# Who computes the denominators, the third transposes and the normalisation in a second attention

## What was changed

The sum of tile 0's exponentials moves from GpSimd to one VectorE reduction. The normalisation of tiles 6 to 15 moves from VectorE to GpSimd, after the sums of the tile three before. On TensorE the third group of transposes stands between the projection of the queries and that of the output, which becomes a function of its own (in steps 2 to 9 the transposes of the late tile stand there too); ScalarE evicts that third group ahead of the queries.

```diff
@@ GpSimd
-            for t in range(T - 1):
+            def normed_columns(t):
+
+                tile = tile_of(0, t)
+                pool.wait_ge(q["a_tx"], t - 1)
+                pool.wait_ge(q["a_xn"], t)
+                pool.wait_ge(q["rstd_done"], 7 + (t - 4) // 4)
+                nc.gpsimd.tensor_scalar(xn[t % 2], xs[:, tile, :], mv[:, tile, 0:1], rstd[:, tile:tile + 1],
+                                        ALU.subtract, ALU.mult).then_inc(q["a_xn"], 1)
+
+            for t in range(1, T - 1):
                 denominators(t)
+                if 3 <= t <= T - 4:
+                    normed_columns(t + 3)
                 if t in (4, 8, 13):
                     reciprocal_roots({4: 7, 8: 8, 13: 9}[t])
@@ TensorE
-            def queries(i, k, x=True, a=True):
+            def queries(i, k, last=False):
 
                 n = 2 * i + k
                 pe.wait_ge(q["a_xt"], n + 1)
-                if x:
-                    for o in range(2):
-                        for m in range(KD):
-                            last = mm(ps[:, 7, P * o:P * o + P], wq1s[:, m, P * o:P * o + P], xa[:, m, :],
-                                      m == 0, m == KD - 1)
-                if a:
-                    pe.wait_ge(q["a_att"], n - 2)
+                for o in range(2):
                     for m in range(KD):
-                        last = mm(ps[:, 7, D:2 * D], xa[:, KD + m, :], wo1s[:, m, :], m == 0, m == KD - 1)
-                last.then_inc(q["a_qm"], 1)
+                        done = mm(ps[:, 7, P * o:P * o + P], wq1s[:, m, P * o:P * o + P], xa[:, m, :],
+                                  m == 0, m == KD - 1)
+                if last:
+                    done.then_inc(q["a_qm"], 1)
+
+            def projection(i, k):
+
+                n = 2 * i + k
+                pe.wait_ge(q["a_xt"], n + 1)
+                pe.wait_ge(q["a_att"], n - 2)
+                for m in range(KD):
+                    done = mm(ps[:, 7, D:2 * D], xa[:, KD + m, :], wo1s[:, m, :], m == 0, m == KD - 1)
+                done.then_inc(q["a_qm"], 1)
@@ TensorE, step1
-                if nxt or p2:
-                    queries(i, k + 1, nxt, p2)
+                if nxt:
+                    queries(i, k + 1)
                 if p1:
                     trans_p(i, k - 1, "a", "_exp", (2,))
+                if p2:
+                    projection(i, k + 1)
+                if p1:
                     pv1(i, k - 1)
@@ TensorE, steps 2 to 9
                 to_row(*LATE_ROWS[n - 2], 4 + n % 2)
                 trans_p(0, n - 1, "a", "_exp", (2,))
+                projection(0, n + 1)
                 pv1(0, n - 1)
@@ ScalarE, step1
                     ev_pt(i, k - 1, "a", (0, 1))
+                if p1:
+                    ev_pt(i, k - 1, "a", (2,))
                 if nxt:
                     ev_q(i, k + 1)
-                if p1:
-                    ev_pt(i, k - 1, "a", (2,))
@@ VectorE, step1 and ahead of it
-            def step1(i, k, nxt=True, last=False):
+            def step1(i, k, last=False):
                 recip1(i, k - 2)
                 soft(i, k, "a", lambda: att1(i, k - 2))
-                if nxt:
-                    xn0(i, k + 2, "a")
                 res1(i, k - 2, last)
...
             soft(0, 1, "a")
+            dve.wait_ge(q["a_exp"], 1)
+            v.tensor_reduce(den[:], sc[0].rearrange("p (h t) -> p h t", h=H), AX.X, ALU.add).then_inc(q["a_den"], 1)
             xn0(0, 3, "a")
@@ VectorE, steps 2 to 9
                 res1(0, n - 2)
-                if norms is not None:
-                    dve.wait_ge(q["rstd_done"], norms + 1)
-                xn0(0, n + 2, "a")
+                if n < 4:
+                    xn0(0, n + 2, "a")
                 norm_stats(tile_of(0, n - 2))
```

More of the change, by code:

```diff
@@ L1026, in _ @@
             net4(5, (6, 5))
-            queries(0, 0, a=False)
+            queries(0, 0, last=True)
             scores1(0, 0)
@@ L1031, in _ @@
             keep_warm(1, 6)
-            queries(0, 1, a=False)
+            queries(0, 1, last=True)
             pe.wait_ge(q["f_tanh"], 12)
@@ L1040, in _ @@
             trans_p(0, 0, "a", "_exp", (0, 1))
-            queries(1, 0, a=False)
+            queries(1, 0, last=True)
             trans_p(0, 0, "a", "_exp", (2,))
@@ L1088, in _ @@
             trans_p(TB - 1, 1, "a", "_exp", (1, 2))
-            queries(TB - 1, 3, x=False)
+            projection(TB - 1, 3)
             pv1(TB - 1, 1)
@@ L1096, in _ @@
             router_xt(1, 2)
-            queries(TB - 1, 4, x=False)
+            projection(TB - 1, 4)
             def s_up(o, f, parts_of=range(2)):
@@ L2227, in _ @@
             res1(5, -2)
-            dve.wait_ge(q["rstd_done"], 9)
-            xn0(5, 2, "a")
             norm_stats(tile_of(5, -2))
@@ L2235, in _ @@
             tiles_of = [[t + j for t in GROUPS[2 * n:2 * n + 2] for j in range(4)] for n in range(2)]
-            step1(TB - 1, 0, nxt=False)
+            step1(TB - 1, 0)
             recip1(TB - 1, -1)
```

## The computation

```python
x = x + tanh(g_xattn[0]) * L0_xattn(layernorm(x), ctx, ctx, mask, ...)
x = x + tanh(g_ffn[0]) * L0_ffn(layernorm(x), ...)      # gated network, 3 cycles
x = x + tanh(g_xattn[1]) * L1_xattn(ctx, layernorm(x), mask, ...)   # here
x = x + tanh(g_ffn[1]) * L1_ffn(layernorm(x), ...)      # experts, top 2 of 8

def L1_xattn(src, tgt, mask, Wq, Wk, Wv, Wo):
    q, k, v = tgt @ Wq.T, src @ Wk.T, src @ Wv.T        # in 16 heads of 16
    scores = where(mask, einsum('bhtd,bhsd->bhts', q, k) / sqrt(16), -inf)
    out = einsum('bhts,bhsd->bhtd', softmax(scores), v)
    return out.reshape(b, t, d) @ Wo.T
```

## Where the time went without the edit

| what | before |
|---|---|
| time, median of 3 runs | 693.76 us (691.56 to 695.01) |
| profiled execution, its own time | 690.65 us |
| span of that execution | 688.7 us |
| TensorE busy with matmuls | 654.9 us, 95% of the span |
| VectorE busy | 395.2 us, 57% |
| ScalarE busy | 300.3 us, 44% |
| GpSimd busy | 196.6 us, 29% |
| TensorE's share of the chain that ended last | 45% |
| mean granted clock of TensorE | 0.992 |

### Its profile

How to read it: one execution, slowest core, us unless ns; L and a number is a source line. 1 busy time by engine, 2 the same in 40 slices (tenths; PEclk the granted TensorE clock), 3 DMA queues, 4 the chain that set the end, 5 groups by cost and what they waited for, 6 DMA issues and landing times.

```text
span 688.7 us, 12339 instructions
## 1 busy us (share of the span) xinstructions
PE 654.9 (95%) x4078; PEld 443.1 (64%) x4079; DVE 395.2 (57%) x988; ACT 300.3 (44%) x569; POOL 196.6 (29%) x223
## 2 busy tenths in 40 slices
PE   8999999999999999859999799999999999999994
PEld 7777777777764343547778645666655876777773
DVE  4688877788833435849888848322344444444431
ACT  3555435434545556536656533111243444444530
POOL 3100000000000001776666400664023233434334
PEclk9999999999999999989999999999999999999998
DMA  9771000000024000000058100332562666667553
GB/s 296 199 242 35 1 0 0 0 0 0 1 92 153 0 2 8 0 2 2 2 190 300 65 29 0 121 120 86 156 178 46 173 178 175 175 175 175 152 116 39
DMA packets 54109, 63.50 MB, mean 92 GB/s; under 512 B 11394, under 2 KB 38100, under 8 KB 54066
## 3 DMA queue, kind: packets, MB, share of 16 engines
q1 hardware_dynamic: 46146, 52.68, 23.5%
q0 software_dynamic: 7920, 10.27, 8.9%
HBM read 46.12 MB, written 16.65 MB: 91 GB/s over the span
## 4 chain that ended last, share of the span: by engine, by line
PE 45%; POOL 2%; DVE 1%; issue 1%; ACT 1%; POOLq 0%; ACTq 0%; DVEq 0%
PE ps L623 41%; PE ps L626 4%; POOL masks L560 1%; POOL out_rows L581 0%; POOL masks L557 0%; POOLq L155 0%; POOL rstd L520 0%; POOL masks L558 0%; ACT work L1466 0%; ACT late L1389 0%; DVE x_rows L2187 0%; DVE x_rows L2161 0%; ACT masks L1389 0%; DVE stats L1859 0%; DVE work L2178 0%
## 5 line engine op out<-in xcount | busy, mean ns | idle before, releaser
L623 PE MATMUL ps<-middle,work 128*128 128x256 f32 (+5 forms) x856 | 173.4, 411 | 1.2 <-ACT work L1389 0.8
L1389 ACT ACTIVATE work<-ps 128x512 f32<-128x512 f32 (+3 forms) x189 | 79.3, 461 | 150.5 <-PE ps L626 129.8
L623 PEld LDWEIGHTS ps<-middle,work 128*128 128x128 f32 (+1 forms) x856 | 113.2, 163 | 49.0 <-issue 30.2
L581 POOL DMA_INDIRECT out_rows<-masks x43 | 67.9, 1578 | 142.2 <-DMA out_rows<-masks 59.5
L623 PE MATMUL ps<-work,late 128*32 128x128 f32 (+2 forms) x928 | 102.9, 312 | 0.2
L623 PEld LDWEIGHTS ps<-work,late 128*32 128x32 f32 (+1 forms) x928 | 82.0, 146 | 21.2 <-issue 9.9
L626 PE MATMUL ps<-consts_sb,work 128*128 128x128 f32 (+1 forms) x520 | 76.5, 277 | 1.9 <-DVE work L1862 1.9
L623 PE MATMUL ps<-early,late 128*128 128x512 f32 (+2 forms) x192 | 77.8, 608 | 0.3 <-ACT early L1539 0.3
L623 PE MATMUL ps<-late,work 32*128 32x154 f32 (+2 forms) x528 | 75.0, 395 | 2.1 <-DVE work L2178 2.1
L626 PEld LDWEIGHTS ps<-consts_sb,work 128*128 128x128 f32 (+1 forms) x520 | 61.8, 142 | 18.2 <-issue 10.8
L520 POOL TENSOR_TENSOR rstd<-var_eps,minus_half 128x4 f32<-128x4 f32 (+1 forms) x11 | 14.3, 1304 | 199.3 <-DVE var_eps L1874 199.2
(11 more groups left out here) (253 smaller groups left out, 874.3 us busy)
## 6 DMA issues: line engine op xcount, KB each, us to landing
late<-in_w SPq DMA_DIRECT2D x36, 512.0 KB, 4.4
early<-in_w SPq DMA_DIRECT2D x16, 512.0 KB, 11.0
expert_rows<-work SPq DMA_DIRECT2D x34, 130.0 KB, 2.8
work<-expert_rows SPq DMA_DIRECT2D x34, 130.0 KB, 3.0
middle<-in_w SPq DMA_DIRECT2D x8, 512.0 KB, 8.3
out_rows<-x_rows SPq DMA_DIRECT2D x4, 512.0 KB, 3.0
x_rows<-in_x SPq DMA_DIRECT2D x2, 768.0 KB, 11.2
late<-in_ws SPq DMA_DIRECT2D x3, 512.0 KB, 4.0
```

The costliest lines, as they stand in the source:

```text
L581: pool.indirect_dma_start(out[:, :], bass.IndirectOffsetOnAxis(ap=index, axis=0), rows, None, compute_op=ALU.add).then_inc(q["e_add"], 16)
L623: return nc.tensor.matmul(o, l, r, start=start, stop=stop, **kw)
L1389: return nc.scalar.activation(o, i, ACT.Copy)
```

## A guess before measuring

The prediction took TensorE to set the pace in the second attention, except where denominators come late. Gains of 6.4 + 2.5 + 0.3 = 9.2 us led to a forecast of 684.5 us, between 680.5 and 689.

## On the chip

Run time went down by 1.3%.

| kernel | median | lowest to highest | runs |
|---|---|---|---|
| before | 693.55 us | 691.56 to 695.01 | 4 |
| changed | 683.91 us | 683.66 to 684.71 | 4 |

The changed kernel takes 0.9865 of the time before (95% interval 0.9839 to 0.9891); by the medians it takes 9.64 us less. The spans of the two traces therefore differ by 6.1 us only (688.7 and 682.6 us), and what follows reads places and waits from the traces and the size of the gain from the medians.

What follows compares the result with a forecast made beforehand.

Steps and rivals of the forecast that it cites:

- First term: Second attention, wait for tile 0's denominators: summed on VectorE, TensorE restarts near 296.5 instead of 302.9, 6.4 us gained.
- Second term: Second attention, normalisation off VectorE from tile 6 on: most of 4.0 us of late-reciprocal waits should return, 2.5 us.
- Third term: Third transposes ahead of the projection: value product waits 0.1 us a step less; 0.5 us at most, 0.3 in the sum.
- The rival: GpSimd becomes the pace: normalisation 1.3 us, exponential later, ten steps lose about 1.2 us each, 697 us; slower given 0.03.

## Looking back

### Why the prediction was right

The prediction was 684.5 us, in a range of 680.5 to 689, and faster with 0.87. Measured were 683.91 us. The cause that it put first is the cause, but the sizes of its three terms were off in ways that cancel, so it is in part luck that the total came within 0.6 us.

**Main cause: TensorE's wait for the first tile's denominators.** Before, GpSimd began the sums of tile 0 only when its last update of the gated network was done, at 297.74 us, and TensorE stood still for 7.73 us; VectorE, too, was idle there, for 8.18 us. With the sum of tile 0 moved to VectorE and nothing else changed, the kernel took 684.54 us against 694.13 before, 9.6 us less by these medians and 8.1 us (5.6 to 10.7) by the ratio of 0.9883, where the whole change brings 9.64 by its medians; with the whole change but that sum left on GpSimd, the wait was 7.78 us again and the time 690.92 us.

**First term, 6.4 us forecast from that wait: right in kind, too small.** The prediction had TensorE restart near 296.5 us. In the trace it restarted at 295.93 instead of 302.91, 6.98 us earlier. It let two smaller items cancel: the slow transposes behind the wait, and the next wait, for tile 1's sums. They did not quite. From the restart to the next step's first operation, the scores, TensorE took 4.57 us instead of 5.94, 1.37 us gained, because its granted clock, at a mean of 0.85 in 300 to 320 us before, stayed at 1.00; the wait for tile 1 was 1.08 us and made that step 0.72 us longer than before. 6.98 + 1.37 - 0.72 = 7.6 us, and in the trace of the kernel with that sum alone the lead is 7.6 us from the step behind on to the end of the attention and into the stage that follows. Of the 1.2 us that the prediction lacked, 0.6 are the earlier restart and 0.65 are the clock, less the next wait. In two further traces, of the changed kernel and of one with the old order of the transposes in its last two steps, that wait was 0.29 us only, and the lead behind it 7.95 and 8.56 us.

The medians say 9.6 us for this part, 2 us more than its trace; the ratio says 8.1 us, and its interval holds both. The profiled execution of before was one of its quickest (690.65 us, mean granted clock 0.992); in 17 runs of before the median clock was 0.986, in six with the sum on VectorE alone 0.995. Timed runs leave no timeline, so it is argued and not shown that what the times give beyond the trace is TensorE at its lower clock.

VectorE's sum took 1.43 us with GpSimd in the middle of its updates. The Trainium skill, "SBUF — State Buffer", section "Who interferes with whom", says that a VectorE reduction doesn't contend with GpSimd for the port pair that the two share, while a `tensor_scalar` can. The trace agrees on both: the reduction took 1.43 us beside GpSimd's updates, as 15 others of its size do without them in the kernel before (1.435 us on average), and a normalisation on VectorE, a `tensor_scalar`, that began just behind a GpSimd addition took 1.37 us, against 0.41 without.

**Second term, 2.5 us forecast from the normalisation: the step that failed.** The prediction gave a normalisation 0.4 to 0.77 us on GpSimd, by a 512-wide operation that takes 0.768 us there. It took 1.224 us for 256 columns, three times the 0.408 us of VectorE. With 4.3 us of sums GpSimd's list is then 5.52 us long, nearly as long as the last steps (5.6 us). In two steps GpSimd also makes the reciprocal square roots of later tiles' variances, 1.03 us each, and waits 0.9 to 1.0 us for the variances first; the prediction's list left that out. Against the kernel with the sum alone, one that also has the normalisation on GpSimd shows a net gain of 0.9 us: TensorE's waits for the widened reciprocals fell by 2.0 us, as forecast in kind and near its 2.5, because VectorE reaches its reciprocal sooner; and in the steps behind those roots TensorE waited 0.58 us, twice, for GpSimd's normalisation. Times alone don't resolve so small a gain (685.75 us with the normalisation back on VectorE, 684.06 for the changed kernel in another set of runs).

The Trainium skill, "GPSIMD Engine Reference", section "Engine selection", calls GpSimd roughly line-rate on operations with one input. The 1.224 against 0.408 us here don't agree, and the measurement decides.

**Third term, 0.3 us forecast from the third transposes: not found in the time.** With the transposes back in the old place the kernel took 684.27 us, with them 683.91 and 684.06. The value product did get shorter (1.08 instead of 1.33 us in the late steps), and the traces are 0.25 to 0.3 us ahead at the scores of the last tile. But ScalarE evicts the queries later, VectorE's residual waits for that, and so the last variances, the last roots and the sums of the second to last tile come later: TensorE's wait for these sums grew from 1.69 to 2.17 us, and to 1.68 again with the old order in the last two steps only. In the traces the clock also fell behind this wait and the stretch from the last tile's scores to the end of the attention took up to 3.0 us longer; but it fell with the shorter wait too, so the wait's length isn't shown to be the reason, and the cause of the fall stays open.

**The rival, GpSimd as the pace at 697 us: its condition came nearly true, its price did not.** It asked for a normalisation of 1.3 us; 1.22 were measured. But 5.52 us of GpSimd's list still fit into steps of 5.6 to 6.5 us, and TensorE waited for the normalisation 1.5 us in all, where the rival had ten steps lose 1.2 us each.

The total was close because the first term brought more than 6.4 us (7.6 in its trace) and the other two together less than 2.8.

### What to carry to other kernels

Where a helper engine takes over a chain of work in a pipeline, look at its first turn by itself: it may still be busy with the stage before, and here one tile given to an engine that was idle there brought more than both changes to the steady state together. Price a wait of the matmul engine with the stretch at a lower clock behind it, not by its idle time alone. And before an operation is moved to GpSimd, look for a row of the same operation and operands on it: a wider one with other operands was 0.77 us, this one 1.22.

### What the runs showed of the hardware

On GpSimd, a 128x256 f32 `tensor_scalar` that subtracts and multiplies by two per-partition scalars, from the rows to another tile, took 1.22 to 1.24 us in all ten uses (1.224 on average), while a 128x512 one that multiplies and adds in place took 0.768 us. Their operations and their operands both differ, and which of them makes the difference was not tried.

The granted clock fell behind both traced waits of over 7 us (means of 0.85 and 0.78 in 300 to 320 us), where eight transposes took 1.92 us instead of 1.04; in the six traces without that wait the clock of this stretch was 1.00. It also fell behind waits of 1.68 to 2.17 us at the end of the attention in five traces, and stayed at 1.00 behind waits of 1.69 and 1.70 us in three.
